# Vision tower, attention stage: denominators packed by DMA, three PSUM banks for maxima and three for scores, one exponential per head

## The chip, the cores and the metric

One core of a Trainium2 chip runs the whole kernel. The metric is the device time of one execution in microseconds. The kernel before takes 3799.0 us (median of 3 runs, 3797.8 to 3802.45). Engines: PE is TensorE (matmuls), PEld its weight loads, DVE is VectorE, ACT is ScalarE, POOL is GpSimd, SP is SyncE, which here only issues DMAs.

## The reference, cut to what matters

For 32 images of 1025 tokens (32 by 32 patches and a class token), width 64:

```python
h = tokens(x);  h = h + state_space_mixer(layernorm(h));  h = h + ffn(layernorm(h))
# ffn, first half: attention with 4 query heads, 2 key/value heads, head size 16
q, k = rope(h_n @ wq.T), rope(h_n @ wk.T);  v = h_n @ wv.T
scores = q @ k.T / 4, causal;  att = softmax(scores);  x = z + (att @ v) @ wo.T
# ffn, second half: 8 experts, the best two of them weighed
out = x + sum_e weight_e * (silu(f @ w1_e.T) * (f @ w3_e.T)) @ w2_e.T
```

The change touches the attention alone.

## The kernel before

`build` (L2092) runs four stages one after the other: `mix` (the mixer), `normalize`, `attend` (L989), and the experts. Of the span of 3800.7 us the image loop of `attend` is the part from about 653 to 2330 us; before it, from about 550 us, stands the attention's prologue for the first images.

`attend` keeps four images in flight. In the iteration of image `now` it computes: the exact scores, exponentials and weighted values of `now`; the row maxima of image `soon` (now+1), which the softmax of `soon` will subtract; the values' projection (`project_v`) and the split into three bf16 parts (POOL, `split_up` L1171) of image `later` (now+2); and the rotated queries and keys (`turn`, 6 matmuls) of image `last` (now+3). The loop runs over all 32 images without a test, so `soon`, `later` and `last` pass the end and are then computed on spare rows.

Queries come in three chunks, `Q_CHUNKS` (L903): 384, 384 and 258 columns. `SETS` (L912) is the list of 18 pairs (chunk, tile of 128 keys) below the diagonal; sets 0 to 2 belong to chunk 0, 3 to 8 to chunk 1, 9 to 17 to chunk 2. Set by set, PE multiplies keys and queries of four heads (`score`, L1392, with a mask matmul L1408 on the diagonal, in sets 0 to 2, 6 to 8 and 15, 16), ACT takes the exponentials (L1226), and PE adds values times probabilities into one bank (`weigh_values` L1412, L1423, float32, mostly two sets after one another). One extra value column of ones gives the sum of the probabilities, the softmax's denominator, in row 16 of each head's 32 rows. `MAX_ITEMS` (41 of them) is the work for the maxima: one bank of scores by PE (L1378, masked by L1382, and L1373 for the last row), reduced by DVE (L1270).

The order of the work in one image is the list `ORDER` (`attention_order` L929), and PE, DVE and ACT walk through it, each doing its part. Each is in order: a wait holds up all that stands behind it. Set t is followed by 2 or 3 maxima; value products come once every two sets; turns stand in sets 3, 5, 7, 8, 9 and at the end of the image.

At the end of a chunk: ACT copies the sums into `unnormed` (L1234, "gather"); PE spreads each head's denominator over its 32 rows by a float32 matmul with a constant (L1459, "denominators"); DVE takes the reciprocal of 128 rows in two halves (L1316, L1319), multiplies (L1324, "norm"); PE applies the output weights (L1465, "output"); DVE adds the input z (L1332). For chunk 2 all that stands after the image's last set.

PSUM has 8 banks: 2 for maxima (0, 1), 4 for scores as two pairs, one pair for two heads (2 to 5), one for the value sums (6), one shared by turns, denominators, outputs and the transposed maxima (7). So an exponential takes two heads from a pair of banks:

```python
for half in range(2):                                                     # L1223
    act.wait_ge(scores, START + now.times(2 * N_SETS, 2 * x + half + 1))
    act.activation(pr[...][0:keys, :, 0:n], psum[0:keys, b:b + 2, 0:n], ACT.Exp, scale=HD ** -0.5)
```

After the last maximum DVE makes the subtrahend (five small operations, L1276 to L1286), PE transposes it (L1389), ACT copies it (L1208), and SP stores it to DRAM and loads it back as three rows of `biased` (`place_shift` L1100: L1107, L1111, L1114). The scores of the next image wait for that (L1398).

SP's program for one image (L1130 to L1149), all on one DMA queue and in this order: z of `soon`, hn of `last`, the copy of `split` to `biased` (L1097, all of it inside SBUF); the parts of `later` to DRAM (L1084) and, that landed, twelve loads of them (L1092); `place_shift`; the store of `x2` (L1146, L1148).

## Time and profile before

| | |
|---|---|
| median of 3 runs | 3799.0 us |
| the profiled execution, its own time | 3802.52 us |
| its span, first to last instruction | 3800.7 us |
| mean granted TensorE clock | 0.935 |
| PE busy, whole span | 3140.5 us (83%) |
| DVE busy, whole span | 2517.8 us (66%) |
| ACT busy, whole span | 1752.6 us (46%) |
| POOL busy, whole span | 672.3 us (18%) |

The shares of the whole span mix four stages. For this change only the attention's loop counts, and there the windows and the timeline say more than the sums. Times in a timeline are from the start of the span; a line "x4" merges four equal instructions that follow one another, and its duration goes from the first start to the last end. A bracket holds the idle time of that engine before the instruction and what ended it.

### The profile page before, as it was taken

How to read it: one execution, taken by the hardware profiler on the slowest of the kernel's cores; microseconds unless marked ns; L12 is line 12 of the kernel's file. 1: busy time of each engine (PE TensorE's matmuls, PEld its weight loads, DVE VectorE, ACT ScalarE, POOL GpSimd, SP SyncE). 2: the span in 40 equal slices, each digit the busy share in tenths (PEclk: the TensorE clock that was granted, in tenths of full speed). 3: DMA queues.
4: the chain of work that ended last, by engine and by line, in shares of the span. 5: the costliest groups of instructions: out<-in, count | busy, mean ns of one | idle time of the engine just before them, and what ended most of it. 6: DMA issues, size and time to landing. Idle time of an engine off the chain costs nothing. (4 is left out here: it accounts for less than half of the span.)

```text
span 3800.7 us, 50188 instructions
## 1 busy us (share of the span) xinstructions
PE 3140.5 (83%) x18724; PEld 1407.5 (37%) x18724; DVE 2517.8 (66%) x3970; ACT 1752.6 (46%) x2747; POOL 672.3 (18%) x404
## 2 busy tenths in 40 slices
PE   6873337888888888888888886999999999999998
PEld 2321113444444444444444442333333333333333
DVE  3884434777767776777777675666666666666666
ACT  4653540444434444434444343555555555555554
POOL 0000003122221222211222211122222122122221
PEclk8986665999999999999999997999999999999999
DMA  3216754344433444333444333000001000000110
GB/s 116 87 61 170 188 144 86 54 80 81 80 63 62 79 81 78 71 65 70 80 81 81 68 58 68 23 23 23 23 23 28 26 23 23 23 23 23 29 31 12
DMA packets 87741, 238.30 MB, mean 63 GB/s; under 512 B 24704, under 2 KB 24704, under 8 KB 84204
## 3 DMA queue, kind: packets, MB, share of 16 engines
q1 hardware_dynamic: 87212, 233.66, 27.9%
q8 instruction: 150, 2.46, 0.3%
q10 hardware_dynamic: 288, 1.44, 0.1%
q14 instruction: 91, 0.75, 0.1%
HBM read 105.25 MB, written 81.87 MB: 49 GB/s over the span
## 5 line engine op out<-in xcount | busy, mean ns | idle before, releaser
L1270 DVE TENSOR_REDUCE a_maxima<-psum 128x1 f32<-128x512 f32 (+4 forms) x1353 | 822.6, 643 | 312.0 <-PE psum L1382 160.7
L1226 ACT ACTIVATE a_probs<-psum 128x516 f32<-128x516 f32 (+5 forms) x1152 | 628.1, 596 | 816.9 <-PE psum L1405 426.1
L1720 ACT ACTIVATE e_gate<-psum,unscale 128x512 f32<-128x512 f32 (+2 forms) x712 | 486.2, 686 | 602.3 <-PE psum L1962 592.5
L1962 PE MATMUL psum<-e_halves,w 128*128 128x512 f16 (+2 forms) x2846 | 726.7, 381 | 19.0 <-ACT e_gate L1720 19.0
L1855 DVE SCALAR_TENSOR_TENSOR e_hidden<-psum,unscale,e_gate 128x512 f32<-128x512 f32 (+2 forms) x711 | 528.1, 745 | 258.9 <-PE psum L1962 192.4
L1378 PE MATMUL psum<-a_split 96*128 96x512 bf16 (+3 forms) x1584 | 471.7, 341 | 104.4 <-DVE a_maxima L1270 92.8
L1962 PEld LDWEIGHTS psum<-e_halves,w 128*128 128x128 f16 (+2 forms) x2846 | 287.2, 107 | 501.9 <-issue 216.9
L1405 PE MATMUL psum<-a_biased 99*128 99x258 bf16 (+5 forms) x2304 | 418.2, 279 | 24.4 <-ACT a_probs L1226 17.6
L1972 PE MATMUL psum<-e_hidden,late 128*64 128x512 f32 (+1 forms) x1048 | 344.8, 629 | 62.9 <-DVE e_hidden L1855 62.5
L1177 POOL TENSOR_TENSOR a_qk<-a_by_cos,a_by_sin 96x1026 f32<-96x1026 f32 x34 | 80.2, 2358 | 1340.7 <-DVE a_x L1332 1284.5
L1423 PE MATMUL psum<-a_probs,a_values 128*32 128x258 f32 (+4 forms) x4608 | 311.3, 387 | 0.0
L1378 PEld LDWEIGHTS psum<-a_split 96*128 96x128 bf16 x1584 | 156.1, 100 | 398.7 <-DVE a_maxima L1270 284.7
L1405 PEld LDWEIGHTS psum<-a_biased 99*128 99x128 bf16 (+1 forms) x2304 | 207.9, 98 | 223.4 <-issue 94.2
L1865 DVE TENSOR_TENSOR e_weighed<-psum,e_spread 128x512 f32<-128x512 f32 x258 | 178.0, 690 | 145.3 <-PE psum L1980 74.8
L1683 POOL TENSOR_TENSOR e_added<-e_added,e_weighed 128x512 f32<-128x512 f32 x128 | 177.1, 1384 | 481.4 <-DVE e_weighed L1865 481.4
L1344 PE MATMUL psum<-a_hn,late 128*96 128x342 f32 x420 | 174.1, 498 | 51.5 <-DMA a_hn<-scratch_hn 41.1
L1382 PE MATMUL psum<-mask_q,ident 128*128 128x128 bf16 x1056 | 213.6, 228 | 0.0
L1976 PE MATMUL psum<-e_hidden,late 126*128 126x512 f32 (+1 forms) x392 | 207.2, 610 | 2.5 <-DVE e_hidden L1855 2.5
L1683 POOL TENSOR_TENSOR e_added<-e_weighed 128x512 f32<-128x512 f32 x64 | 81.2, 1269 | 658.2 <-DVE e_weighed L1865 658.2
L1408 PE MATMUL psum<-mask_k,ident 128*128 128x128 bf16 x1024 | 187.6, 224 | 0.0
L1423 PEld LDWEIGHTS psum<-a_probs,a_values 128*32 128x32 f32 x4608 | 119.5, 109 | 119.7 <-issue 76.5
L737 PE MATMUL psum<-n_h,consts 128*128 128x342 f32 x96 | 50.9, 698 | 133.3 <-DVE n_h L864 133.3
(231 smaller groups left out, 3832.6 us busy)
## 6 DMA issues: line engine op xcount, KB each, us to landing
a_biased<-a_split SPq DMA_DIRECT2D x33, 1154.2 KB, 9.6
a_split<-scratch_parts SPq DMA_DIRECT2D x204, 128.2 KB, 4.7
scratch_parts<-a_parts SPq DMA_DIRECT2D x34, 577.1 KB, 3.6
a_split<-scratch_parts SPq DMA_DIRECT2D x204, 64.1 KB, 5.0
a_hn<-scratch_hn SPq DMA_DIRECT2D x35, 256.5 KB, 5.9
e_x<-scratch_x SPq DMA_DIRECT2D x17, 513.0 KB, 4.3
e_h<-scratch_h SPq DMA_DIRECT2D x17, 513.0 KB, 5.1
a_z<-scratch_z SPq DMA_DIRECT2D x33, 256.5 KB, 4.7
```

Of the source, the lines that this page charges most:

```text
L1226: act.activation(pr[(2 * x + half) % RING][0:keys, :, 0:n], psum[0:keys, b:b + 2, 0:n], ACT.Exp, scale=HD ** -0.5)\
L1270: dve.tensor_reduce(to, got, AX_X, ALU.max).then_inc(max_taken, 1)
L1378: ins = pe.matmul(bank[b][:, a * n:(a + 1) * n], x[0:SPLIT, h + a, P * tile:P * (tile + 1)], x[0:SPLIT, NH + (h + a) // 2, first:first + n ...
L1382: ins = pe.matmul(bank[b][:, (a + 1) * n - P:(a + 1) * n], chip.ident16[:, :], chip.mask_q16[:, :], start=False, stop=True)
L1405: ins = pe.matmul(bank[b][0:keys, 0:n], x[0:BIASED, NH + half, P * j:P * j + keys], x[0:BIASED, 2 * half + a, first:first + n], start=True ...
L1423: ins = pe.matmul(summed[32 * h:32 * (h + 1), first - lo:hi - lo], v[m.slot][:, j, h // 2, :], pr[(2 * t + h // 2) % RING][:, h % 2, 0:n], ...
L1683: pool.tensor_tensor(added[f][:, :], (weighed[0] if p == 1 else added[f])[:, :], weighed[p][:, :], ALU.add).then_inc(adds, 1)
L1720: act.activation(gate[y % GATE_RING][0:held, :], bank[A_BANKS[y % 2]][0:held, :], ACT.Silu, scale=chip.unscale[0:held, 0:1]).then_inc(gate ...
L1855: dve.scalar_tensor_tensor(hidden[i][0:held, :], bank[B_BANKS[y % 2]][0:held, :], chip.unscale[0:held, 1:2], gate[y % GATE_RING][0:held, : ...
L1962: ins = pe.matmul(to[0:held, :], weights[:, at:at + held], cut(halves[slot][b], c), start=part == 0, stop=part == 1)
L1972: return pe.matmul(to[D * half:D * (half + 1)], w2(e // 2, FULL, half), h[e], start=start, stop=stop)
L1976: return pe.matmul(to, w2(PAIRS + q, held), h[NE + j][0:held], start=start, stop=stop)
```

## The change

Three things are done together.

1. The denominators. The four rows that hold them are brought by a DMA (SBUF to SBUF) into a tile `den` of 128 rows by 12 columns; DVE inverts that small tile ("invert"); a DMA stores it to DRAM; a third DMA loads it back, each head's 384 numbers repeated over 32 rows, as `recip`. The matmul L1459 and the two big reciprocals go. `unnormed` gets two buffers. SP does these steps in `turn_denominators`, between its other transfers.
2. PSUM. Banks 0, 1, 2 are for maxima, 3, 4, 5 for scores, one head per bank. Each head has its own exponential and its own semaphore step.
3. The order. The end of a chunk is spread out: for chunk 0 invert, norm and output stand in sets 5, 8, 9, for chunk 1 in sets 11, 14, 15, for chunk 2 in sets 1, 4, 5 of the next image. Turns stand in sets 3, 6, 7, 10, 12, 13. After the last set only the sums' copy and `project_v` are left. Work on images past the last one is left out, on all engines. POOL starts its split after turn 5.

SP's order in an image is now: hn of `last`; the copy to `biased`; the three denominator transfers of the previous image's chunk 2; the store of its x2; z of `soon`; the transfers of chunk 0; the parts and split loads of `later`; the transfers of chunk 1; `place_shift`.

```diff
+LAGGING = ("invert", "norm", "output")
+END_OF_CHUNK = {1: [("invert", 2)], 4: [("norm", 2)], 5: [("output", 2), ("invert", 0)], 8: [("norm", 0)],
+                9: [("output", 0)], 11: [("invert", 1)], 14: [("norm", 1)], 15: [("output", 1)]}
+TURN_AT = {3: 0, 6: 1, 7: 2, 10: 3, 12: 4, 13: 5}
...
-        order += [x for x in step if x[0] != "norm"] + [("scores", t)]
+        ends = END_OF_CHUNK.get(t, ())
+        order += [x for x in ends if x[0] == "output"] + [("scores", t)]
...
         order += items[:1]
-        order += [x for x in step if x[0] == "norm"]
-        if not step and t >= 3 and turns < 5:
-            order.append(("turn", turns))
-            turns += 1
+        order += [x for x in ends if x[0] != "output"]
+        if t in TURN_AT:
+            order.append(("turn", TURN_AT[t]))
         order += items[1:]
...
-    return order + [("values", x) for x in after[N_SETS]] + [("gather", 2)] + turns_left + [
-        ("denominators", 2), ("project_v", 0), ("norm", 2), ("output", 2)]
+    return order + [("values", x) for x in after[N_SETS]] + [("gather", 2), ("project_v", 0)]
...
-        MAX_BANKS, SCORE_BANKS, SUM_BANK, SHARED_BANK = (0, 1), (2, 4), 6, 7
+        MAX_BANKS, SCORE_BANKS, SUM_BANK, SHARED_BANK = (0, 1, 2), (3, 4, 5), 6, 7
...
+            def turn_denominators(m, c):
+                n = m.times(3, c)
+                sp.wait_ge(unnormed_ready, START + n + 1)
+                sp.dma_start(den[:, :], unnormed[n % 2][HD:P:32, :]).then_inc(den_loaded, 16)
+                rows_dram = dram["recip"].tensor
+                sp.wait_ge(inverted, START + n + 1)
+                sp.dma_start(bass.AP(rows_dram, 0, [[12, P], [1, 12]]), den_recip[:, :]).then_inc(recip_stored, 16)
+                sp.wait_ge(recip_stored, START + 16 * (n + 1))
+                if n > 0:
+                    sp.wait_ge(y_ready, START + n)
+                sp.dma_start(recip[:, :], bass.AP(rows_dram, 0, [[384, NH], [0, 32], [1, 384]])).then_inc(recip_loaded, 16)
...
-                    sp.wait_ge(shared_read, START + now.times(len(SHARED), PROLOGUE_SHARED))
-                    load_z(soon)
-                    load_hn(last)
-                    copy_biased(soon)
-                    sp.wait_ge(max_scores, START + soon.times(N_MAX))
-                    sp.wait_ge(biased_loaded[later.slot], START + later.of_slot(16))
-                    lay_out_split(later)
-                    place_shift(soon, use(now, ("shift_rows", 0)))
...
+                    if last.number < images:
+                        sp.wait_ge(v_ready, START + now.times(1, 2))
+                        sp.wait_ge(shared_read, START + use(soon, "turn", 5))
+                        load_hn(last)
+                    if soon.number < images:
+                        sp.wait_ge(scores, START + now.times(NH * N_SETS))
+                        copy_biased(soon)
+                    if now.number > 0:
+                        earlier = turn_images(i, k - 1)[0]
+                        turn_denominators(earlier, 2)
+                        store_x2(earlier)
+                        if soon.number < images:
+                            load_z(soon)
...
+                    turn_denominators(now, 0)
+                    if later.number < images:
+                        lay_out_split(later)
+                    turn_denominators(now, 1)
+                    if soon.number < images:
+                        place_shift(soon, use(soon, "shift_rows", 0))
...
-                            for half in range(2):
...
+                            for h in range(NH):
+                                unit = now.times(NH * N_SETS, NH * x + h)
+                                act.wait_ge(scores, START + unit + 1)
+                                act.activation(pr[(2 * x + h // 2) % RING][0:keys, h % 2, 0:n],
+                                               bank[SCORE_BANKS[unit % 3]][0:keys, 0:n], ACT.Exp, scale=HD ** -0.5)\
                                    .then_inc(exps, 1)
...
+            def end_of_chunk(m, kind, c):
+                if kind == "invert":
+                    dve.wait_ge(den_loaded, START + 16 * (n + 1))
...
+                    dve.reciprocal(den_recip[:, :], den[:, :]).then_inc(inverted, 1)
+                elif kind == "norm":
+                    dve.wait_ge(recip_loaded, START + 16 * (n + 1))
+                    dve.wait_ge(unnormed_ready, START + n + 1)
+                    dve.tensor_tensor(y[:, 0:w], unnormed[n % 2][:, 0:w], recip[:, 0:w], ALU.mult).then_inc(y_ready, 1)
...
-                    pe.wait_ge(max_taken, START + m.times(N_MAX, q - 1))
+                    pe.wait_ge(max_taken, START + m.times(N_MAX, q - 2))
...
-                    pe.wait_ge(exps, START + m.times(2 * N_SETS, max(2 * t + half - 1, 0)))
+                for h in range(NH):
+                    unit = m.times(NH * N_SETS, NH * t + h)
+                    if unit > 2:
+                        pe.wait_ge(exps, START + unit - 2)
+                    b = SCORE_BANKS[unit % 3]
```

## Rows read from the trace of the kernel before

**Rows 1.** Groups, image loop: count | busy us, mean ns | idle before, releasers

```profile
L1270 DVE TENSOR_REDUCE a_maxima<-psum 128x1 f32<-128x512 f32 (+4 forms) x1312 | 797.2, 643 | 308.5 <-PE psum L1382 158.8 <-PE psum L1378 105.9 <-PE psum L1373 41.9
...
L1378 PE MATMUL psum<-a_split 96*128 96x512 bf16 (+3 forms) x1536 | 448.8, 336 | 101.3 <-DVE a_maxima L1270 90.2
...
L1316 DVE RECIPROCAL a_recip<-psum 128x192 f32<-128x192 f32 (+1 forms) x96 | 117.6, 1225 | 45.6 <-PE psum L1459 45.6
L1319 DVE RECIPROCAL a_recip<-psum 128x192 f32<-128x192 f32 (+1 forms) x96 | 114.7, 1195 | 0.0
```

**Rows 2.** Windows: length, busy us of PE, PEld, DVE, ACT, POOL, clock, DMA

```profile
1500.00:1552.00 52.00, 44.36 (x390) 22.86 (x391) 38.58 (x66) 21.37 (x42) 10.50 (x5) 1.00 0.39 74
653.00:2330.00 1677.00, 1434.30 (x12256) 732.58 (x12256) 1209.64 (x2047) 684.98 (x1344) 345.55 (x159) 0.98 0.40 73
```

**Rows 3.** Line L1389, once an image: ns min/median/max, first and last start

```profile
L1389 PE MATMUL psum<-ident,a_shift_parts x33: 259/259/346, 649.0 to 2323.8; 128*99 128x128 bf16 x33
```

**Rows 4.** Timeline inside one image, around the end of a chunk

```profile
1362.27 0.77 PE L1344 MATMUL psum<-a_hn,late 128*96 128x342 f32 x2
...
1362.87 0.74 PE L1378 MATMUL psum<-a_split 96*128 96x512 bf16 x2
...
1366.45 0.89 PE L1459 MATMUL psum<-a_unnormed,consts 128*128 128x384 f32 x2 [0.50 <-DVE a_by_cos L1257]
...
1367.17 0.61 PE L1405 MATMUL psum<-a_biased 99*128 99x258 bf16 x4
...
1367.65 1.09 ACT L1226 ACTIVATE a_probs<-psum 128x516 f32<-128x516 f32 x2 [2.25 <-PE psum L1405]
...
1369.20 0.34 PE L1378 MATMUL psum<-a_split 96*128 96x384 bf16 x1 [0.97 <-DVE a_maxima L1270]
```

**Rows 5.** Timeline at the end of one image and the start of the next

```profile
1331.74 0.26 PE L1389 MATMUL psum<-ident,a_shift_parts 128*99 128x128 bf16 x1 [1.47 <-DVE a_shift_parts L1286]
...
1332.40 0.30 SPq L1107 DMA_DIRECT2D scratch_shift<-a_shift_row  x1
...
1332.82 0.82 PE L1344 MATMUL psum<-a_hn,late 128*96 128x342 f32 x2
...
1333.75 0.23 SPq L1111 DMA_DIRECT2D a_biased<-scratch_shift  x1
...
1334.84 2.02 PE L1354 MATMUL psum<-late,a_hn 128*128 128x32 f32 x18
...
1337.93 0.34 PE L1405 MATMUL psum<-a_biased 99*128 99x384 bf16 x1
```

**Rows 6.** The same for SP: its DMA issues

```profile
1338.48 0.48 SPq L1146 DMA_DIRECT2D scratch_x<-a_x  x1
...
1340.17 0.59 SPq L1076 DMA_DIRECT2D a_z<-scratch_z  x1
...
1353.47 6.71 SPq L1092 DMA_DIRECT2D a_split<-scratch_parts  x12
```

**Rows 7.** DMA issues, 700 to 2280 us: count, KB, median us to landing

```profile
a_biased<-a_split SPq DMA_DIRECT2D x30, 1154.2 KB, 9.6
...
a_split<-scratch_parts SPq DMA_DIRECT2D x180, 64.1 KB, 5.0
scratch_parts<-a_parts SPq DMA_DIRECT2D x30, 577.1 KB, 3.6
```

**Rows 8.** Exponentials and sum copies by shape, image loop

```profile
L1234 ACT ACTIVATE a_unnormed<-psum 128x384 f32<-128x384 f32 x64 | 31.8, 497 | 0.0
...
L1226 ACT ACTIVATE a_probs<-psum 128x260 f32<-128x260 f32 x64 | 21.3, 385 | 26.2 <-PE psum L1408 26.2
```

**Rows 9.** Timeline: PE had waited for a DMA

```profile
1081.53 0.82 PE L1344 MATMUL psum<-a_hn,late 128*96 128x342 f32 x2 [1.28 <-DMA a_hn<-scratch_hn]
```

**Rows 10.** Window around it (third from last: the granted clock)

```profile
1080.00:1087.00 7.00, 5.51 (x18) 2.16 (x16) 4.30 (x6) 2.69 (x5) 3.38 (x2) 0.76 0.70 179
```

**Rows 11.** Timeline: the last image's store

```profile
2331.02 0.48 SPq L1146 DMA_DIRECT2D scratch_x<-a_x  x1
```

177 lines of the change are left out of this document (89 added, 88 removed).

## Prediction

> **What bounds the kernel now.** I read the page's 40 slices first: the attention loop is the middle of the span, with PE busy eight tenths and DVE seven. The groups of its instructions come next [rows 1]. What to see: DVE's maxima take 797 us in all (24.9 us an image), and both sides wait: DVE 308 us for PE's scores, PE 101 us for DVE's reductions. The reciprocals cost DVE 232 us, 7.3 us an image. The windows [rows 2] say that neither is full: of 52 us PE is busy 44.4, DVE 38.6, ACT 21.4. An image takes (2323.8 - 649.0)/32 = 52.3 us [rows 3].
>
> PE's busy time overstates its work, since a matmul counts until its result is out. The work is start to start: four score matmuls of 258 columns take 0.61 us, the last of them 0.27, so 0.113 apart, 0.44 ns a column [rows 4]. By that, an image's scores (4626 columns and 1024 of masks, four heads) take 9.9 us, the maxima (23500 columns) 10.4; the values, float32, four times as long a column but four heads side by side, 7.8 and nine gaps of 0.2 for the change of weights, 9.6; six turns at 0.60 (1362.27 to the matmul at 1362.87), 3.6; denominators 0.72 (1366.45 to 1367.17), 0.72 and 0.5, 1.9; outputs 2.2; project_v 1.9; the transposition 0.2. Sum 39.7. So PE waits 12.6 us of 52.3, most of it for DVE: with two banks it can be only two maxima ahead, and a reciprocal of 1.35 us holds it up (0.97 us at 1369.20 [rows 4]).
>
> **The change, part by part.** I worked through one steady image in the new order by hand, PE, DVE, ACT and SP side by side, with the durations above and zero at the transposition L1389 (times with a plus). What came out:
>
> *PE's work.* The denominators go: 39.7 - 1.9 = 37.8 us.
>
> *DVE.* Six reciprocals go (7.3 us), three of 12 columns come. The nearest rows are reciprocals of 192 and 129 columns, 7 ns a column; between 0.1 and 0.4 us each, I take 0.25. DVE's work becomes 31.5 us, and with three banks PE may be three maxima ahead. DVE stops being what PE waits for in most sets; that removes the larger part of the 12.6 us.
>
> *One exponential per head.* An exponential of 260 columns takes 385 ns; a copy of 384 columns on the same engine 497 [rows 8]. ACT's sum rises from 21.4 to about 27 us of 52, which costs nothing by itself. But four heads now share three banks. In a set of 258 columns the first head's scores are out after 0.27 us, ACT starts 0.1 later (1367.17 + 0.11 + 0.27, against 1367.65 [rows 4]), ends after 0.385, and PE goes on 0.05 later: the fourth head can start at 0.81, where before it started at 0.33. That is 0.48 us; 0.49 for 384 columns (0.345 + 0.1 + 0.497 + 0.05 against 0.50), 0.35 where a mask matmul lengthens PE's own path. Over 18 sets: 6 x 0.48 + 3 x 0.49 + 8 x 0.35 + 0.3 = 7.5 us. Before, pairs of banks had next to none of it. PE is now the fuller engine, so I count it in full; the bounds are 0 (all of it falls where PE would wait for DVE anyway) and 7.5.
>
> *The end of an image.* Before, the next image's first scores start 6.19 us after the transposition (1331.74 to 1337.93), behind a turn, the denominators, project_v and the output [rows 5]. What stays is values, project_v (1.85 us) and the wait for the shifted rows: their store is issued at +0.66 and the load at +2.01, so a small transfer lands 1.35 us after its issue, and the rows are there at about +3.5. Project_v ends at +3.7. First scores at +3.9.
>
> *The first block.* SP issues hn at +4.0 (it waits for project_v), the copy to biased at +4.65, and only then, at +5.3, the small transfer of the previous image's denominators, on the same queue. The copy is 1154 KB and lands 9.6 us after its issue, behind z and hn [rows 7]; with hn alone ahead of it I take 8.5, so +13.1. Behind it the small one lands at +13.3. The bounds are +6.7 (it passes by) and +14.5. DVE comes to invert, behind maximum 3, at +8.5 and stands there; behind it stand maxima 4 and on. PE does maxima 4, 5, 6, the scores of set 2 and two values, to +10.5, then needs a bank. DVE inverts by +13.6, reduces maximum 4, and PE goes on at +14.2: **3.7 us** of block in each image. Covered are the store and load of the reciprocals (1.35 and some 2.5 us: at +17.6, while norm stands at +19.7).
>
> *The second and third blocks.* After output 2 (DVE done at +21.3) SP issues the x2 store (0.48 and 0.6 us), z (0.6), and chunk 0's denominators at +23.3, behind z; the x2 store stood before z in the same way [rows 6]. They land at +26.5. DVE stands at invert 0 from +24.6 and PE, three maxima ahead, loses 0.85 us. Then SP stores the reciprocal, stores the parts (3.6 us to land [rows 7]), issues twelve split loads from +33 (5.6 to 6.7 us [rows 6]) and chunk 1's denominators after them, behind a queue that holds 5 us [rows 7]: +43.5, where DVE stands since +42.6. PE loses 0.35. POOL's split, moved to turn 5, ends before SP wants it. PE also waits for y before the three outputs: 0.85, 0.75, 0.5.
>
> *Sum of an image.* 37.8 + 7.5 + 3.7 + 0.85 + 0.35 + 2.1 + 1.5 for the chain before the transposition [rows 5] + 0.3 = 54.1 us, against 52.3: **+1.8 us**.
>
> *Ends.* The prologue's maxima are bound by DVE before and after: nothing. Image 0 has no first block: 49.8, -2.5. Image 29 has no turns: -1.7. Image 30 has no turns and no project_v: -3.6. Image 31 has no maxima and runs at ACT's pace (72 exponentials, 21 to 23 us): from its transposition 29.8 us to the last values, then copy, three transfers (1.35, 1.35, 2.5), invert, norm, output and add, 8 us, in all 37.8 to the last store, where before it was 52.3 and 7.2 ((2331.02 - 2323.8) [rows 3, 11]): -21.7. Sum -29.5.
>
> *The clock.* After a PE wait of 1.28 us [rows 9] the granted clock of 7 us was 0.76 [rows 10]: for half of them 1.2 GHz instead of 2.4. In the loop it is 0.98. With a block of 3.7 us I add 0.3 us an image, 9 in all; more is a rival below.
>
> Images 1 to 28 give 28 x 1.8 = 50. The profiled execution's own time 3802.5 + 50 - 29.5 + 9 = 3832; the median of the runs stands 3.5 below that execution, so **3829 us**.
>
> A rule that speaks against the change: the measured small transfer, 1.35 us from issue to the next step of SP [rows 5], against the Trainium skill, "DMA: Bandwidth & Descriptors", Anatomy of one DMA, which gives a fixed cost of about 2.0 us (fitted on GpSimd's path). By that figure an estimate would put the second and third blocks 0.65 us higher each, 36 us in all, 3865 us. I go by the row.
>
> **The rivals.**
> *A, the other side: the first block isn't there.* Its place is den's transfer behind the copy to biased. If the 16 rings let it pass, it lands before +8.5, and from there on the block is nothing. For it: it is tiny. Against: hn and the copy are issued behind z and land in that order and ever later (the copy 9.6 us [rows 7]). It gives -3.7 x 28 = -104: 3725 us.
> *B: the fourth head's wait is hidden.* PE still waits for DVE in sets with three maxima (3 x 0.61 of DVE against 0.66 + 0.93 of PE), so half of the 7.5 may cost nothing: -106, 3723 us. Against: sets with values or turns are PE's.
> *C: the clock falls after each block.* Half speed over as long a stretch as in [rows 10] (half of 7 us) costs PE 1.7 us instead of 0.3: +39, 3868 us. For it: a third of this wait was enough once [rows 9, 10]. Against: the chain of 1.47 us before each transposition [rows 5] comes in every image and the mean is still 0.98 [rows 2]. The Trainium skill, "TensorE: Matmul & The Clock Gate", HAM oscillation, tells of a kernel that waits for data in each step and so begins each step cold; by that rule C is the forecast. The trace agrees in single places only.
> *D: small transfers are slower among big ones*, 2.0 us instead of 1.35, since queues are fuller than in [rows 5]. Blocks two and three grow by 0.65 each, +36: 3865 us.
>
> **How the numbers follow.** Forecast 0.42, A 0.24, B 0.10, C 0.16, D 0.08. The walk itself may be off by 1.5 us an image, so the forecast's own range is 3787 to 3871, and 0.05 of its chance lies below 3791. A measurement tells 0.2%, 7.6 us, from no change. Faster: A, B and 0.05 = 0.39; same 0.07 of the forecast; slower, the rest and C, D = 0.54. The range goes from A and B (3723, less 8 for the walk) to C with D (3904).
>
> **What would show it.** Right: DVE's longest wait in the loop is of the small reciprocal for den's transfer, some 4 to 5 us an image; PE waits for ACT at the scores some 0.4 us a set; the next image's first scores start 3.9 us after the transposition; the last image takes some 20 us less; an image takes 54 us. Wrong: den lands within 2 us of its issue; PE's waits before scores are small; an image under 51 us; or a clock under 0.9 in the loop.

## The result, and the profile after

The changed kernel takes **4223.1 us** (median of 4 runs, 4205.78 to 4230.93) against 3798.4 us: ratio 1.111 [1.107, 1.115], slower by about 425 us. The forecast was 3829 us in a range of 3715 to 3904: the sign was right, the size was not, and the result lies outside the range.

The profiled span is 4220.9 us, 420.2 more than before. All of it is in the attention's loop. First the transposition that stands once in each image, the line that answers to [rows 3], with its first and last start:

```profile
L1445 PE MATMUL psum<-ident,a_shift_parts x32: 259/346/348, 642.1 to 2698.2; 128*99 128x128 bf16 x32
```

Then two windows of the changed kernel, the whole loop and the 11.6 us behind one transposition (length, then the busy time of PE, PEld, DVE, ACT and POOL, the granted clock, the DMA share, GB/s):

```profile
642.10:2698.20 2056.10, 1556.80 (x11616) 794.92 (x11616) 1068.52 (x1876) 754.08 (x2411) 326.21 (x145) 0.84 0.34 66
1510.40:1522.00 11.60, 11.23 (x82) 8.77 (x83) 1.97 (x3) 4.17 (x16) 0.00 (x0) 0.52 0.41 96
```

An image takes (2698.2 - 642.1)/31 = 66.3 us, where 54.1 was forecast and 52.3 measured before. The granted clock of the loop is 0.84 instead of 0.98 [rows 2]; behind the transposition it is 0.52, so PE stands at 1.2 GHz for nearly that whole stretch. For each image of the loop PE is busy 50.2 us and idle 16.1, where it was busy 44.7 and idle 7.6 before [rows 2]. So the time went two ways: 5.5 us more an image are work, though the denominators' matmuls are gone from it, and the slower clock is seen in it; 8.5 us more are waits. The waits have three causes.

The first is seen on DVE, just ahead of the transposition (timeline of one image; start, duration, engine and line; PEld and ACT lines are left out):

```profile
1505.86 2.12 POOL L1236 TENSOR_TENSOR a_parts<-a_qk,a_parts 96x1026 bf16<-96x1026 f32 x1
1505.90 2.13 DVE L1335 TENSOR_SCALAR a_shift_parts<-a_shift 128x33 bf16<-128x33 f32 x1
1508.06 2.06 POOL L1238 TENSOR_TENSOR a_parts<-a_rest,a_parts 96x1026 bf16<-96x1026 f32 x1
1508.06 0.20 DVE L1337 SCALAR_TENSOR_TENSOR a_shift_rest<-a_shift,a_shift_parts 128x33 f32<-128x33 f32 x1
1508.29 1.87 DVE L1340 CAST a_shift_parts<-a_shift_rest 128x33 bf16<-128x33 f32 x1
1510.19 0.20 DVE L1342 TENSOR_TENSOR a_shift_parts<-a_shift_rest,a_shift_parts 128x33 bf16<-128x33 f32 x1
...
1510.44 0.35 PE L1445 MATMUL psum<-ident,a_shift_parts 128*99 128x128 bf16 x1 [4.73 <-DVE a_shift_parts L1342]
...
1512.77 3.82 PE L1410 MATMUL psum<-late,a_hn 128*128 128x32 f32 x18
...
1516.52 0.50 PE L1461 MATMUL psum<-a_biased 99*128 99x384 bf16 x1
```

Two DVE operations of 33 columns end within 0.05 us of two POOL operations of 1026, at 1508.03 and 1510.16. Each lasts until its neighbour on POOL ends. PE stands idle 4.73 us, where it was 1.47 before [rows 5]; `project_v`, a little later, runs at half clock and takes 3.82 us (1.85 was counted, [rows 5] show 2.02), and the first full scores come 6.08 us after the transposition instead of the forecast 3.9. The groups of the loop say the same of all images (count, busy us, mean ns, idle time ahead):

```profile
L1335 DVE TENSOR_SCALAR a_shift_parts<-a_shift 128x33 bf16<-128x33 f32 x30 | 47.9, 1598 | 1.0
L1340 DVE CAST a_shift_parts<-a_shift_rest 128x33 bf16<-128x33 f32 x30 | 47.5, 1585 | 1.0
L1355 DVE TENSOR_TENSOR a_y<-a_unnormed,a_recip 128x384 f32<-128x384 f32 (+1 forms) x91 | 62.7, 689 | 0.4 <-DMA a_recip<-scratch_recip 0.2
L1351 DVE RECIPROCAL a_den_recip<-a_den 128x12 f32<-128x12 f32 x92 | 20.9, 227 | 249.9 <-DMA a_den<-a_unnormed 249.9
```

The same operations in the kernel before:

```profile
L1279 DVE TENSOR_SCALAR a_shift_parts<-a_shift 128x33 bf16<-128x33 f32 x32 | 5.9, 185 | 1.1
L1284 DVE CAST a_shift_parts<-a_shift_rest 128x33 bf16<-128x33 f32 x32 | 5.8, 182 | 1.1
L1324 DVE TENSOR_TENSOR a_y<-a_unnormed,a_recip 128x384 f32<-128x384 f32 (+1 forms) x96 | 49.5, 515 | 3.3
```

The products `a_y` are longer too, 689 ns in the mean against 515. The last line of the changed kernel's groups is the second cause: DVE stands 249.9 us for the transfer of the denominators, 8.3 us for each of the 30 images. The third is a small wait of PE for ACT that is now everywhere, the third line below. Of the view of waits (us in total, times, the longest):

```profile
DVE a_den_recip L1351 <- DMA a_den<-a_unnormed: 239.4, 84, 4.8
...
PE psum L1445 <- DVE a_shift_parts L1342: 122.5, 29, 4.7
PE psum L1461 <- ACT a_probs L1280: 113.0, 416, 0.6
...
PE psum L1486 <- DVE a_y L1355: 80.9, 84, 1.4
```

SP's queue shows the path of the denominators, and the kernel's last image shows the same transfers with nothing else in the queues:

```profile
1448.88 0.59 SPq L1128 DMA_DIRECT2D a_biased<-a_split  x1
1449.52 0.61 SPq L1153 DMA_DIRECT2D a_den<-a_unnormed  x1
1458.02 0.34 SPq L1156 DMA_DIRECT2D scratch_recip<-a_den_recip  x1
1459.44 0.55 SPq L1160 DMA_DIRECT2D a_recip<-scratch_recip  x1
...
2743.67 0.54 SPq L1153 DMA_DIRECT2D a_den<-a_unnormed  x1
2745.53 0.23 DVE L1351 RECIPROCAL a_den_recip<-a_den 128x12 f32<-128x12 f32 x1 [6.23 <-DMA a_den<-a_unnormed]
2745.78 0.32 SPq L1156 DMA_DIRECT2D scratch_recip<-a_den_recip  x1
2747.19 0.53 SPq L1160 DMA_DIRECT2D a_recip<-scratch_recip  x1
2751.56 0.43 DVE L1355 TENSOR_TENSOR a_y<-a_unnormed,a_recip 128x258 f32<-128x258 f32 x1 [5.80 <-DMA a_recip<-scratch_recip]
```

Behind the copy to `biased`, den's trip to the reciprocal (which ends as the store is issued) takes about 8.3 us (1449.52 to 1458.02, less the reciprocal's 0.23). Alone it takes 1.86 us. The store takes 1.41 and the load, 192 KB, 4.37.

### The profile page after: what moved, and what is told of

Same layout as the page of the kernel before. It is cut to its first block and busy times, and to the rows that moved or that the text cites. A ratio compares the mean times of both kernels' runs of the same rounds, so it can differ in the third digit from the quotient of the medians.

```text
span 4220.9 us, 50774 instructions
## 1 busy us (share of the span) xinstructions
PE 3293.4 (78%) x18367; PEld 1483.2 (35%) x18367; DVE 2378.7 (56%) x3810; ACT 1845.6 (44%) x3894; POOL 660.3 (16%) x394
## 5 line engine op out<-in xcount | busy, mean ns | idle before, releaser
L1326 DVE TENSOR_REDUCE a_maxima<-psum 128x1 f32<-128x512 f32 (+4 forms) x1312 | 798.2, 641 | 704.2 <-PE psum L1438 449.7
L1280 ACT ACTIVATE a_probs<-psum 128x258 f32<-128x258 f32 (+5 forms) x2304 | 718.5, 387 | 1042.7 <-PE psum L1461 605.4
L1461 PE MATMUL psum<-a_biased 99*128 99x258 bf16 (+5 forms) x2304 | 544.4, 306 | 137.6 <-ACT a_probs L1280 126.5
L1461 PEld LDWEIGHTS psum<-a_biased 99*128 99x128 bf16 (+1 forms) x2304 | 222.8, 103 | 449.4 <-ACT a_probs L1280 294.1
L1477 PE MATMUL psum<-a_probs,a_values 128*32 128x258 f32 (+4 forms) x4608 | 373.1, 451 | 0.0
L1438 PE MATMUL psum<-mask_q,ident 128*128 128x128 bf16 x1024 | 235.6, 252 | 0.0
L1464 PE MATMUL psum<-mask_k,ident 128*128 128x128 bf16 x1024 | 225.3, 245 | 0.0
L1477 PEld LDWEIGHTS psum<-a_probs,a_values 128*32 128x32 f32 x4608 | 137.6, 125 | 130.8 <-issue 61.4
L1351 DVE RECIPROCAL a_den_recip<-a_den 128x12 f32<-128x12 f32 x96 | 21.8, 228 | 269.2 <-DMA a_den<-a_unnormed 269.2
```

Of the source, the lines that this page charges most:

```text
L1280: act.activation(pr[(2 * x + h // 2) % RING][0:keys, h % 2, 0:n], bank[SCORE_BANKS[unit % 3]][0:keys, 0:n], ACT.Exp, scale=HD ** -0.5)\
L1326: dve.tensor_reduce(to, got, AX_X, ALU.max).then_inc(max_taken, 1)
L1438: ins = pe.matmul(bank[b][:, (a + 1) * n - P:(a + 1) * n], chip.ident16[:, :], chip.mask_q16[:, :], start=False, stop=True)
L1461: ins = pe.matmul(bank[b][0:keys, 0:n], x[0:BIASED, NH + h // 2, P * j:P * j + keys], x[0:BIASED, h, first:first + n], start=True, stop=no ...
L1477: ins = pe.matmul(summed[32 * h:32 * (h + 1), first - lo:hi - lo], v[m.slot][:, j, h // 2, :], pr[(2 * t + h // 2) % RING][:, h % 2, 0:n], ...
```

## The experiments

The theory after the first look: the time comes from POOL's split lying over the chain of small operations that makes the subtrahend, from den's place in SP's queue, and from the clock that falls in the waits these make. The rivals: that the waits are the new bank sharing's, or that the clock alone is at fault. Ratios are against the kernel before on the same chip; a difference in us is a ratio's difference times 3799.

### 1. The three parts of the change, taken away one at a time

**POOL's split after the chain.** The changed kernel, with the split waiting for the chain's last step:

```diff
+                        pool.wait_ge(shift_steps, START + now.times(NSHIFT, NSHIFT))
                         split_up(later, use(later, "turn", 5))
```


> The changed kernel, but POOL's split of an image starts only after the five small DVE operations before the transposition. Theory P (POOL's split, laid by the change over those operations, stretches them from 1.5 to 4.4 us, and the idle PE then starts each image at half clock): the operations L1335 and L1340 fall from 1.6 us to 0.2 each, the wait of PE before the transposition from 4.4 to 1.5 us, which alone is 3 x 30 = 90 us, and the half clock of the first 10 us of each image mostly goes, another 60 to 120 us: 4223 becomes 4020 to 4070. Rival Q (the transfers' waits and the fourth head's wait keep PE idle and its clock low anyway): only the 90 us, 4130. Rival R (the small operations are slow for another reason): no change, 4223.

Measured: 4052.3 us, ratio 1.069 [1.066, 1.072], 158 us less than the change, and the two operations are short again (so are the products, 549 and 419 ns by shape):

```profile
L1336 DVE TENSOR_SCALAR a_shift_parts<-a_shift 128x33 bf16<-128x33 f32 x30 | 5.6, 185 | 1.0
L1341 DVE CAST a_shift_parts<-a_shift_rest 128x33 bf16<-128x33 f32 x30 | 5.5, 182 | 1.0
```

**The same cause put into the kernel before**: two spare POOL additions of 1026 columns over its chain.

```diff
+                    pool.wait_ge(max_taken, START + soon.times(N_MAX, 39))
+                    for n in range(2):
+                        pool.wait_ge(spared, START + now.times(2, n))
+                        pool.tensor_tensor(spare[0:QK, :], chip.const(C_COS, TP)[0:QK, :],
+                                           chip.const(C_SIN, TP)[0:QK, :], ALU.add).then_inc(spared, 1)
```


> The kernel before, with two spare POOL additions (96x1026, 2.4 us each, constants into a scratch tile nobody reads) started when maximum 39 of an image has been reduced, so that they lie over the five small DVE operations. Theory P: those take some 3 us more in each of 32 images, 95 us, and the longer PE wait brings the half clock to more image starts, up to 2 us each: 3799 becomes 3890 to 3960. Rival R: 3799, the additions are beside everything else.

Measured: 3943.0 us, 1.040 [1.038, 1.043], +153 us. The second of the five operations is stretched tenfold, the others keep their length:

```profile
L1286 DVE TENSOR_SCALAR a_shift_parts<-a_shift 128x33 bf16<-128x33 f32 x32 | 57.5, 1797 | 1.1
```

The 57.5 us of this line were 6 us without POOL beside it; the kernel pays three times the difference. The loop's clock is 0.89 (1827.2 us from the first to the last transposition, against 1674.8 [rows 3]). Together the two runs show the cause from both sides. How much of either difference is the wait and how much the clock behind it they don't part.

**Den's transfer on a queue of its own**, ACT's, in the changed kernel:

```diff
-                sp.wait_ge(unnormed_ready, START + n + 1)
-                sp.dma_start(den[:, :], unnormed[n % 2][HD:P:32, :]).then_inc(den_loaded, 16)
...
+                            act.wait_ge(unnormed_ready, START + n + 1)
+                            if n > 0:
+                                act.wait_ge(inverted, START + n)
+                            act.dma_start(den[:, :], unnormed[n % 2][HD:P:32, :]).then_inc(den_loaded, 16)
```


> The changed kernel, but the transfer that brings the denominators is issued by ACT on ACT's own DMA queue, right behind the copy of the sums, and no longer stands behind SP's copy to biased, z, and split loads. Theory D (the prediction's first, second and third block): DVE's waits for it (3.5, 2.8 and 4.5 us in an image) go, PE gains some 5 us an image at the clock it has, so 4223 becomes 4060 to 4090. Rival (PE is held by POOL's split, the clock and the fourth head's wait, the blocks are absorbed): under 40 us less, 4185 or more.

Measured: 4020.3 us, 1.060 [1.057, 1.063], 193 us less. DVE's wait for den fell from 249.9 us for 92 chunks to 18.5 for the 80 of this view (22.2 for 92):

```profile
L1353 DVE RECIPROCAL a_den_recip<-a_den 128x12 f32<-128x12 f32 x80 | 17.7, 221 | 18.6 <-DMA a_den<-a_unnormed 18.5
```

It was the queue's order and not the transfer's size that made DVE stand.

**The banks and the exponentials as before**, in the changed kernel:

```diff
-MAX_BANKS, SCORE_BANKS, SUM_BANK, SHARED_BANK = (0, 1, 2), (3, 4, 5), 6, 7
+MAX_BANKS, SCORE_BANKS, SUM_BANK, SHARED_BANK = (0, 1), (2, 4), 6, 7
...
-                            for h in range(NH):
+                            for half in range(2):
```


> The changed kernel with the banks of before: two for maxima, two pairs for scores, one exponential for two heads. Theory S (four heads on three banks make PE wait in each set, 7.5 us an image at most): 4223 becomes 4000 to 4100. Rival B of the prediction (that wait is hidden, and the third bank for maxima is worth more): the same or up to 60 us more.

Measured: 4176.1 us, 1.101 [1.098, 1.104]: only 38 us less. Most of the loss doesn't come from the bank sharing.

**The banks and the exponentials alone**, put into the kernel before (the lines above the other way round):

> The kernel before with the change's banks alone: three for maxima, three for scores, one exponential per head. Theory S (the fourth head's wait costs PE up to 7.5 us an image and the third bank gives little): 3799 becomes 3900 to 4000. The rival (the third bank for maxima pays for it, as four to two banks in the changed kernel changed little): 3760 to 3830.

Measured: 3920.2 us, 1.036 [1.033, 1.038], +136 us: more than three times what taking it out of the changed kernel gave back. Where it goes is seen behind the transposition (timeline of PE):

```profile
1531.58 0.26 PE L1389 MATMUL psum<-ident,a_shift_parts 128*99 128x128 bf16 x1 [1.10 <-DVE a_shift_parts L1286]
...
1536.72 3.65 PE L1354 MATMUL psum<-late,a_hn 128*128 128x32 f32 x18
...
1541.36 0.50 PE L1405 MATMUL psum<-a_biased 99*128 99x384 bf16 x1
```

PE's wait is 1.10 us, no longer than before, yet `project_v` takes 3.65 us and the first full scores start 9.78 us after the transposition instead of 6.19 [rows 5]. It is so in every image: in the 10 us behind the transposition the granted clock is 0.58 in the mean of 30, and 0.93 in the kernel before. What differs ahead of it is that the last sets' scores now wait for ACT, but in the 6 us up to the transposition PE is busy 4.2 us in the mean, and 4.1 before; why the clock falls in one and not in the other isn't shown. Over the loop PE waits 127.2 us for ACT at the scores instead of 17.6, and 9.5 instead of 96.2 for the maxima, so the third bank for maxima pays back much of what the sharing of three for scores costs:

```profile
PE psum L1405 <- ACT a_probs L1226: 127.2, 464, 0.6
...
PE psum L1378 <- DVE a_maxima L1270: 9.5, 31, 0.3
```

### 2. The clock by itself

**That kernel again, with five spare matmuls of 512 columns ahead of the transposition's wait**, so that PE isn't idle in it:

```diff
+                for _ in range(5):
+                    pe.matmul(shared[:, :], chip.ident16[:, :], chip.spread16[:, 0:512], start=True, stop=True)
                 pe.wait_ge(shift_steps, START + m.times(NSHIFT, NSHIFT))
```


> The kernel before with the change's banks alone (3920 us, half clock 376 us of the loop, all of it from the transposition on), and five spare matmuls of 512 columns into the shared bank in PE's idle 1.5 us before each transposition. Theory C (the loss of that run is the clock: the stretch around the transposition is so thin that a little less PE work tips it to half clock for 10 us in every image): half clock falls below 100 us, the time to 3790 to 3830. Rival S (it is the wait of the fourth head itself): 3910 to 3960, since the spare work only comes on top.

Measured: 3831.1 us, 1.012 [1.008, 1.015]. Some 91 us of the 136 came back with the clock. The loop as a window, without the spare matmuls:

```profile
653.00:2438.00 1785.00, 1562.05 (x12112) 822.00 (x12112) 1193.82 (x2028) 765.67 (x2470) 337.64 (x155) 0.90 0.37 67
```

And with them:

```profile
653.00:2342.00 1689.00, 1480.55 (x12233) 752.75 (x12257) 1191.29 (x2028) 762.71 (x2465) 337.65 (x155) 0.97 0.38 71
```

**The kernel before with the same spare matmuls**, as the measure of what they are worth by themselves:

> The kernel before with the same five spare matmuls. It has 76 us of half clock in its loop, half of it worth some 25 us. Theory C: 10 to 30 us faster than before, 3770 to 3790. If spare work costs PE time: up to 30 us slower.

Measured: 3781.4 us, 0.998 [0.997, 1.000]: next to nothing, since the clock there was 0.98 already. So the bank sharing and the exponentials cost 1.012 - 0.998, about 51 us, or 1.6 us an image, once the clock is held.

### 3. The repairs together

**POOL after the chain and den on ACT's queue:**

> The changed kernel with both repairs: POOL's split after the small DVE operations, and the denominators brought on ACT's queue. Taken apart they gave 171 and 203 us. If they are two causes that add: 4223 becomes 3850. If both work through the same half clock, less than the sum: 3880 to 3950. If one brings out a new wait (the store and load of the reciprocals, or the fourth head): 3950 or more.

Measured: 3920.9 us, 1.036 [1.034, 1.039]. The two together give 283 us, less than the 351 of both taken apart (158 and 193).

**And the old banks:**

> The run with both repairs and, besides, the banks of before (two for maxima, two pairs for scores, an exponential for two heads): what is left of the change is the packed denominators, the spread-out order and the missing surplus work. Theory: with the blocks gone the fourth head's wait shows in full, so this is 100 to 200 us under the run with both repairs, 3720 to 3780, and under the kernel before (7.3 us of reciprocals an image less on DVE). Rival: as in the run with only the banks put back, 30 to 60 us under it.

Measured: 3913.5 us, 1.033 [1.031, 1.036]: some 11 us for the banks now, within the intervals.

**Two banks for maxima and four single ones for scores**, in place of the pairs:

```diff
-MAX_BANKS, SCORE_BANKS, SUM_BANK, SHARED_BANK = (0, 1, 2), (3, 4, 5), 6, 7
+MAX_BANKS, SCORE_BANKS, SUM_BANK, SHARED_BANK = (0, 1), (2, 3, 4, 5), 6, 7
```


> The run with both repairs, with two banks for maxima and four single banks for scores, still one exponential per head. It parts the number of banks from the number of exponentials. If the fourth head's wait for a bank is what costs, this equals the run with the banks of before; if ACT's 36 more exponentials cost, it equals the run with both repairs.

Measured: 3905.0 us, 1.030 [1.027, 1.033]. The intervals of this and the run before overlap; against three banks and three it is 25 us less, clear of both intervals. As the exponentials are one per head in both, this points to the fourth head's wait for a bank and not to their number, and it is small in this order of work.

**All three repairs and the spare matmuls:**

> The changed kernel with POOL's split late, the denominators on ACT's queue and the banks of before (3913 us, half clock 423 us of the loop), and the same spare matmuls. Half clock begins there at +1 to +4 of an image and again at +48, where PE waits for y. Theory C: the first of the two goes, 5 to 8 us of half clock an image, 2 to 3 us of time: 3820 to 3860. Rival: unchanged, 3900 to 3930.

Measured: 3898.4 us, 1.029 [1.027, 1.032], 16 us less than without the spare matmuls, with intervals that overlap. `project_v`'s matmuls are at full clock again (mean 268 ns against 380 in the change), but the loop's clock is only 0.89, so it now falls elsewhere. Two waits are left, of PE for the products (109.0 us in this view) and of DVE for the reciprocals:

```profile
L1358 DVE TENSOR_TENSOR a_y<-a_unnormed,a_recip 128x384 f32<-128x384 f32 (+1 forms) x86 | 43.8, 509 | 87.1 <-DMA a_recip<-scratch_recip 86.7
```

**Turn 5 at the image's end**, without the spare matmuls, so that PE has work near the transposition:

```diff
-TURN_AT = {3: 0, 6: 1, 7: 2, 10: 3, 12: 4, 13: 5}
+TURN_AT = {3: 0, 6: 1, 7: 2, 10: 3, 12: 4}
...
-    return order + [("values", x) for x in after[N_SETS]] + [("gather", 2), ("project_v", 0)]
+    return order + [("values", x) for x in after[N_SETS]] + [("gather", 2), ("turn", 5), ("project_v", 0)]
```


> The run with POOL's split late, the denominators on ACT's queue and the banks of before, with turn 5 put back to the end of the image, ahead of project_v, where it stood before the change. It is real float32 work in the thin stretch. Theory C: less half clock at the start of an image (now 7 us), 3860 to 3890 against 3913. Rival: the end of the image is only 0.6 us longer and nothing is gained: 3910 to 3935.

Measured: 3904.4 us, 1.031 [1.029, 1.034], the same as without it within the intervals.

### 4. What is left: the reciprocals' way through DRAM

**The reciprocals' store and load on POOL's queue**, out of SP's order:

```diff
+                pool.dma_start(bass.AP(rows_dram, 0, [[12, P], [1, 12]]), den_recip[:, :]).then_inc(recip_stored, 16)
+                pool.wait_ge(recip_stored, 16 * (n + 1))
...
+                pool.dma_start(recip[:, :], bass.AP(rows_dram, 0, [[384, NH], [0, 32], [1, 384]])).then_inc(recip_loaded, 16)
```


> The filled run with all repairs (3898 us), with the store and load of the reciprocals on POOL's DMA queue, so that they stand neither behind the copy to biased nor behind the split loads. Theory T (their trip is what is left): DVE's 87 us of waits for recip and most of PE's 109 us for y go, and the half clock from +44 of an image on: 3790 to 3830. Rival O (the new order itself): 3880 to 3900. If POOL's own queue is slower for small transfers: 3900 or more.

Measured: 4042.7 us, 1.067 [1.064, 1.070], 144 us more. DVE's wait for the reciprocals grew from 86.7 us to 203.6:

```profile
L1368 DVE TENSOR_TENSOR a_y<-a_unnormed,a_recip 128x384 f32<-128x384 f32 (+1 forms) x79 | 40.4, 511 | 203.6 <-DMA a_recip<-scratch_recip 203.6
```

**The twelve split loads earlier**, behind the transfers of chunk 2 and ahead of the x2 store:

```diff
                         turn_denominators(earlier, 2)
+                        if later.number < images:
+                            lay_out_split(later)
                         store_x2(earlier)
...
                     turn_denominators(now, 0)
-                    if later.number < images:
-                        lay_out_split(later)
```


> The filled run with all repairs, SP issuing the parts and split loads before the x2 store, z and chunk 0's reciprocals. Then chunk 1's trip (+40.9 to +46 of an image) is free, 5 to 3 us; chunk 0's may be late instead. Theory T: 20 to 60 us less than 3898. Rival O: no change.

Measured: 3976.0 us, 1.049 [1.046, 1.052], 75 us more. The brackets of the products, by chunk, tell what these two runs have in common. Without either, DVE waits 2.7 us an image for chunk 1's reciprocals and 0.2 for those of the others. Here it waits 5.8 us for chunk 0's and at most 0.5 for the others; with the reciprocals on POOL's queue 6.6 for chunk 0's and 0.9 for chunk 1's. In both runs SP issues the parts and the twelve split loads earlier (in the run before, because it no longer stops for the reciprocals), and they then lie ahead of chunk 0's reciprocals or beside them: in one image of that run the load was issued at 1462.19, the split loads from 1461.74 on, and the product started at 1469.70, 7.5 us later. Since the wait is nearly the same here, with all of it issued by SP, what made it grow was what else was under way, and not POOL as the issuer. With the transfers I could only move the waits, so I took them away.

**The denominators by a matmul again, in the new order**: PE spreads them as before, DVE takes one reciprocal of 128 rows per chunk; old banks, POOL after the chain, spare matmuls.

```diff
-                sp.dma_start(den[:, :], unnormed[n % 2][HD:P:32, :]).then_inc(den_loaded, 16)
...
+                pe.matmul(shared[:, 0:w], chip.const(C_DEN), unnormed[m.times(3, c) % 2][:, 0:w],
+                          start=True, stop=True).then_inc(shared_ready, 1)
...
-                    dve.reciprocal(den_recip[:, :], den[:, :]).then_inc(inverted, 1)
+                    dve.reciprocal(recip[:, 0:w], shared[:, 0:w]).then_inc(shared_read, 1)
```


> The filled run with all repairs, but the denominators spread by PE and inverted by DVE in 128 rows as before, at the places of the new order. No transfer is left in the chunk's end. Theory T: the trip cost more than the 7 us of reciprocals that it saved, so this is 3740 to 3800, at or under before. Rival O: 3900 to 3950, since DVE and PE get their work back on top.

Measured: 3844.1 us, 1.015 [1.012, 1.017], 56 us less than with the transfers, although DVE has the long reciprocals back:

```profile
L1343 DVE RECIPROCAL a_recip<-psum 128x384 f32<-128x384 f32 (+1 forms) x92 | 211.7, 2301 | 5.3 <-PE psum L1481 0.8
```

211.7 us of DVE work are cheaper than 20.9 us with three transfers in the chain. In this order, the part of the change that was to save DVE's time is a loss in itself.

**The same with three banks for maxima and three for scores:**

> The run before this one with three banks for maxima and three for scores, one exponential per head. Theory S: as on the kernel before with the clock filled, 30 to 50 us more than with the old banks. If the third maxima bank helps where DVE is fuller: the same.

Measured: 3910.6 us, 1.033 [1.029, 1.036], +68 us. In this setting the bank sharing costs 2.1 us an image.

### 5. The order of the work

**The order of before**, with the work past the last image left out and the split of POOL right behind turn 5:

```diff
-END_OF_CHUNK = {1: [("invert", 2)], 4: [("norm", 2)], 5: [("output", 2), ("invert", 0)], 8: [("norm", 0)],
-                9: [("output", 0)], 11: [("invert", 1)], 14: [("norm", 1)], 15: [("output", 1)]}
-TURN_AT = {3: 0, 6: 1, 7: 2, 10: 3, 12: 4, 13: 5}
...
+                later = [[("invert", c), ("norm", c)], [], [("output", c)]]
```


> The run with the denominators by matmul (3844 us), with the order of before: denominators and norm one set after the chunk, output two sets on, chunk 2's and turn 5 at the image's end, SP's transfers in their old order. What is left of the change is that no work is done for images past the last. Theory O (the new order costs the last 55 us): 3750 to 3770, under before by the last image's maxima and turns (some 20 to 30 us) and the filled clock. Rival: if leaving out the surplus work gives nothing, 3785 to 3800; if the order is not it, 3830 or more.

Measured: 3902.7 us, 1.027 [1.025, 1.029], slower than in the new order. The trace shows the first cause again, in another place:

```profile
1437.87 2.35 POOL L1218 TENSOR_TENSOR a_parts<-a_by_cos,a_by_sin 96x1026 bf16<-96x1026 f32 x1
1438.08 2.43 DVE L1341 TENSOR_TENSOR a_y<-a_unnormed,a_recip 128x258 f32<-128x258 f32 x1
...
1456.69 0.54 DVE L1341 TENSOR_TENSOR a_y<-a_unnormed,a_recip 128x384 f32<-128x384 f32 x1
```

The product of chunk 2, on the path to the next image's scores, takes 2.43 us beside POOL; a bigger one without POOL takes 0.54. In the loop the products of chunk 2 take 2237 ns in the mean, 429 in the kernel before:

```profile
L1341 DVE TENSOR_TENSOR a_y<-a_unnormed,a_recip 128x258 f32<-128x258 f32 x32 | 71.6, 2237 | 1.1
```

**POOL's split after the last output of the previous image, and the reciprocals in halves as before:**

```diff
+                            pool.wait_ge(shared_read, START + use(turn_images(i, k - 1)[0], "output", 2))
...
-                    dve.reciprocal(recip[:, 0:w], shared[:, 0:w]).then_inc(shared_read, 1)
+                    dve.reciprocal(recip[:, 0:w // 2], shared[:, 0:w // 2]).then_inc(inverted, 1)
...
+                    dve.reciprocal(recip[:, w // 2:w], shared[:, w // 2:w]).then_inc(shared_read, 1)
```


> The run before it with POOL's split started after the previous image's output 2, as in the kernel before, and the reciprocals in halves. Theory P and O: y back at 0.51 us, an image at 52.2 us, the surplus work of the last images gone: 3760 to 3785, 15 to 35 us under before. Rival: something else in the rebuilt kernel (the order of SP's transfers) costs the 100 us: 3850 or more.

Measured: 3778.5 us (median of 12 runs), ratio 0.996 [0.994, 0.997]: faster than both kernels. All products are short (mean 515 ns), as the group says:

```profile
L1345 DVE TENSOR_TENSOR a_y<-a_unnormed,a_recip 128x384 f32<-128x384 f32 (+1 forms) x93 | 47.9, 515 | 8.4
```

and the loop, as a window, has the clock of before:

```profile
653.00:2262.00 1609.00, 1406.05 (x11948) 712.70 (x11948) 1162.29 (x1967) 661.26 (x1297) 318.47 (x147) 0.98 0.39 72
```

POOL's place and the halves were changed together here; of the 118 us that they gave, the products' length accounts for 58 directly (1.8 us in 32 images), the rest isn't parted.

This is nearly the kernel before with two things more: no surplus work at the end, and the spare matmuls (`unnormed` has two buffers, POOL waits for the chain as well, and SP's transfers stand in a slightly different order). The spare matmuls alone gave 0.998 [0.997, 1.000], and the intervals meet at 0.997. The two profiled executions tell where the difference lies: an image takes 52.15 us here and 52.17 there, while the last image, from its transposition to its store, takes 46.2 us here (2261.27 to 2307.48) and 58.5 there (2257.63 to 2316.17). So the loop gained nothing, and the work left out at the end some 12 us.

Between 1.015, the denominators by matmul in the new order, and 0.996 lie 71 us. Surplus work isn't among their causes, since both kernels leave it out, and neither is POOL beside the products, which are short in both (547 and 416 ns in the new order, 558 and 428 here). An image takes 54.6 us there and 52.15 here. What is left is the order of the work, the halves and SP's order; they weren't parted.

## Why the prediction was wrong

**What held.** The sign, and by luck: the largest term that it added was the 7.5 us of the fourth head, and with the 2.1 that was measured in its place the same sum gives 48.7 us an image, a faster kernel. The blocks: DVE stands for den some 8.3 us an image, where 4.8, 1.9 and 0.9 were forecast (7.6). The sum is close, the shares are not: by the brackets of the trace DVE waits 2.7 us for chunk 2's, 1.8 for chunk 0's and 3.9 for chunk 1's, which stands behind the split loads. PE's waits for the maxima are 5.1 us an image (154.4 us in the loop, up to 4.1 at a time), where the blocks were to cost 4.9. Den's transfer behind the copy to `biased` was counted as 8.0 us and took 8.3, and the run with den on ACT's queue shows that a free queue removes the wait. So rival A was wrong. The small reciprocal (227 ns, forecast 0.25 us). PE's waits for the products: 80.9 us, 2.8 an image in the 29 of the view, where 2.1 was forecast. The rows of the shift: their load is issued 2.1 us after the transposition (2.01 was taken).

**The step that failed first** is a half sentence: "POOL's split, moved to turn 5, ends before SP wants it". It was costed by who waits for its end, and not by what it lies beside. So it stood in the sum at nothing. In its new place it stretched two operations on the one chain that everything waits for, from 0.18 to 1.6 us, and made PE's wait 4.1 us in the mean instead of 1.5. Taking it away gave back 158 us, and putting it into the kernel before cost 153. No row of before showed a DVE operation slowed on that path, but the question could have been put: the split's operations and their lengths were in the trace, and so was the chain. The Trainium skill, "SBUF — State Buffer", Who interferes with whom, says that DVE and GpSimd share a pair of ports which one instruction holds for as long as it lasts, that `cast` and `tensor_scalar` can want it, that `tensor_tensor` with both inputs in SBUF collides with GpSimd's reads, and that `tensor_reduce` never does on this chip. The traces agree in each: 1.87 us for the cast, 2.13 for the scalar operation, 2.43 for the product of two SBUF tiles. The reduction at the head of the same chain reads SBUF too and lies wholly beside a POOL operation, and takes 0.27 us as before; the maxima, which read PSUM, are unmoved:

```profile
1503.77 2.13 POOL L1235 TENSOR_TENSOR a_rest<-a_qk,a_parts 96x1026 f32<-96x1026 f32 x1
1505.59 0.27 DVE L1332 TENSOR_REDUCE a_shift<-a_maxima 128x33 f32<-128x99 f32 x1
...
L1326 DVE TENSOR_REDUCE a_maxima<-psum 128x1 f32<-128x512 f32 (+4 forms) x1261 | 769.3, 641 | 693.9 <-PE psum L1438 441.1 <-PE psum L1434 186.8 <-PE psum L1429 61.1
```

**The clock term** was mis-sized: 0.3 us an image were added, 9 in all, and rival C gave 1.4 more (3868 us, chance 0.16). The loop's clock fell from 0.98 to 0.84. A lower bound of what that costs is in one line: `project_v`'s 18 matmuls took 3.82 us instead of 2.02 [rows 5], 1.8 us in each image, and the stretch at half clock behind a transposition was some 11 us long and not 3.5. In the 10 us behind the transposition the granted clock was 0.52 in the mean of 30 images. PE's busy time gives an estimate from the other side: 5.5 us more an image, and the denominators' 1.9 on top, since they are gone. The evidence that I set against C, that a chain of 1.47 us in each image leaves the mean at 0.98, held only for what PE did around it: with one exponential per head a shorter wait, of 1.1 us, was followed by a long stretch at half clock in that image, and the loop's clock was 0.90. The Trainium skill, "TensorE: Matmul & The Clock Gate", HAM oscillation, describes this outcome, a kernel that waits in each step and begins each step cold; the trace agrees, with 0.52 behind the transposition. So C named the right mechanism, at a fraction of its price. The sum of an image also holds a term of 0.3 without a name; if it was this one, it was counted twice, 9 us.

**The fourth head's wait** was counted in full, 7.5 us an image. With the clock held it was 1.6 us in the order of before and 2.1 in the new one, whatever the third bank for maxima gives included. Rival B, that it is hidden in part, was right of this term, and its gain was drowned by the others.

**The transfers.** 1.35 us for the store held (1.41). The reciprocals' load was put at "some 2.5" and takes 4.37 us with empty queues; den's own trip 1.86 and not 1.35. The load brings 192 KB; the row that I had priced the trips by was of a transfer of 24.8 KB. Rival D's 2.0 us fits den's trip, but not for its reason, fuller queues, since these were empty. Among other traffic the load was later still (7.5 us in the run with POOL's queue), and with den's wait gone DVE waits 86.7 us for the reciprocals.

**The last image** was to save 21.7 us. It takes 55.5 us to the last store (2698.15 to 2753.64), where before it was 60.8 ([rows 11], 2331.02 less the last real transposition at 2270.17; the prediction had 59.5): it saves 5. The tail of one chunk alone is 10 us (2743.67 to 2753.64), with den, store and load one after another, where 8 was taken. The rest of the miss is in the sets before it, 45.5 us where 29.8 was taken: PE's granted clock was 0.77 there, and it waited 3.9 us for the products.

**How it adds up.** The single parts, each taken out of the changed kernel, give 158 (POOL), 193 (den's queue) and 38 us (banks), 389 in all, of the 421 that the change costs (0.111 x 3799); all three together give 294. From the 127 us that stay, 16 went by filling PE's wait and 56 with the transfers; the last step, the order of the work with the halves and SP's order, gave 71 and so ended 16 below the kernel before. That the parts overlap was measured; that they do so through the clock, since each wait slows the work of the others, is argued, not shown.

## What to carry to other kernels

When work moves to another place in time, ask what it will lie beside and not only who waits for its end: here GpSimd operations of 2 us held short VectorE operations until they ended, 1.4 us more in the mean for each of two in a chain of five, and the kernel paid some three times what the chain lost. A small transfer costs what stands ahead of it in its queue, and a detour through DRAM is paid as a chain of trips: count them with prices of transfers of their own size, and ask what will be under way beside them. And a wait of 1 us on TensorE had no fixed price: the clock stayed up behind it in one kernel and fell in another. A few spare matmuls in the wait are the test that tells the clock's part from the wait's own.

## What the runs showed of the hardware that was not expected

- A DVE operation of 33 columns, 0.18 us alone, lasts until the GpSimd operation beside it ends, 1.6 us in the mean and 2.13 in the rows above; a reduction of 99 columns in the same chain keeps its 0.27 us beside GpSimd.
- The granted clock behind a wait of 1.10 us was at 1.2 GHz for about the next ten microseconds in one kernel (`project_v` 3.65 us, mean clock 0.58), and behind one of 1.47 us [rows 5] at 2.4 GHz in another (`project_v` 2.02 us, mean clock 0.93). Five spare matmuls in the first one's wait brought its loop from 0.90 to 0.97, worth 91 us.
- A load of 192 KB from DRAM took 4.37 us with nothing else in the queues, and 7.5 us with the twelve split loads beside it, though those were on another queue.
